# A Mamba and expert block on one core: first chunk's dt repeated by TensorE, first normalisation split in halves, half a gate projection moved forward

### What does this kernel compute?

```python
x = x + conv_ref(_ln_c(x), ...)          # x: (4, 256, 24, 24) f32
t = _to_tokens(x)
t = t + ffn_ref(_ln_t(t), ...)           # 8 experts, 512 tokens, top 2, applied to batch 0's first 512 tokens
x = _from_tokens(t, x)

# conv_ref: pixel shuffle by 2 -> sequences of 1 + 2304 steps, width 64; then a Mamba block:
xz = seq @ in_proj_w.T;  u, z = split(xz)                       # 128 channels each
u = silu(conv4(u) + conv_b)
dt, Bm, Cm = split(u @ x_proj_w.T, [4, 20])                     # 16 states
dt = softplus(dt @ dt_proj_w.T + dt_proj_b);  A = -exp(A_log)
h = exp(dt[:, :, None] * A) * h + (dt * u)[:, :, None] * B[:, None, :]   # along the sequence
y = (h * C).sum(states) + u * D;  out = (y * silu(z)) @ out_proj_w.T
# ffn_ref: gate and up projection of each expert, limited SwiGLU, down projection, weights added up
```

### What does the change do?

There are three parts. First, the repeated dt of chunk 0 no longer goes through HBM: VectorE builds a selection matrix SEL from the identity, TensorE multiplies it with DTS four times (once for each group of 32 channels) into banks of PSUM, and VectorE copies each result to DTREP[0]; C of chunk 0 is written before the repeated dt*u is read, and the counts of the dt store are one lower from then on. Second, the exponential of the first batch's normalisation is taken for each half by itself, the scaling of a half waits for its own one only, and the first u projection waits for one scaled half instead of two. Third, of expert 7's gate projection the first half is issued ahead of expert 5's down projection behind the loop; expert 7's remaining gate half, its up projection and expert 6's down projection keep their order.

```diff
         DD = sb("DD", [P, P])
+        SEL = sb("SEL", [P, NR, 4, 32])
         AVG = sb("AVG", [P, P])
...
         s_rc = [sem(f"c_repeated{p}") for p in range(2)]
-        s_fdt = [sem(f"first_dt_repeated{h}") for h in range(2)]
+        s_sel = sem("selection_made")
+        s_fdp = sem("first_dt_repeated_in_psum")
+        s_fdt = sem("first_dt_repeated")
         s_fdu = [sem(f"first_du_repeated{h}") for h in range(2)]
...
                                  scr_du[k].rearrange("(r d) t -> d r t", r=NR)).then_inc(s_rdu[par], 16)
-                sp.wait_ge(s_odt, 16 * (k + 1))
+                sp.wait_ge(s_odt, 16 * k)
                 passed(sp, s_da, 16 * (k - 1))
...
                 sp.dma_start(scr_du[0], DU[:]).then_inc(s_odu, 16)
-                sp.wait_ge(s_dts, 1)
-                sp.dma_start(scr_dt[0], DTS[:]).then_inc(s_odt, 16)
+                sp.wait_ge(s_c, 1)
+                sp.dma_start(scr_c[0].rearrange("n q t -> q n t"), CROW[:]).then_inc(s_oc, 16)
                 sp.wait_ge(s_odu, 16)
-                sp.wait_ge(s_odt, 16)
                 for h in range(2):
-                    for dst, src, done in ((DUREP, scr_du, s_fdu), (DTREP, scr_dt, s_fdt)):
-                        for n in range(4):
-                            sp.dma_start(dst[0][32 * n:32 * n + 32, 2 * h:2 * h + 2, :],
-                                         src[0][64 * h:64 * h + 64].rearrange("(r d) t -> d r t", r=2)).then_inc(done[h], 16)
-                    if h == 0:
-                        sp.wait_ge(s_c, 1)
-                        sp.dma_start(scr_c[0].rearrange("n q t -> q n t"), CROW[:]).then_inc(s_oc, 16)
+                    for n in range(4):
+                        sp.dma_start(DUREP[0][32 * n:32 * n + 32, 2 * h:2 * h + 2, :],
+                                     scr_du[0][64 * h:64 * h + 64].rearrange("(r d) t -> d r t", r=2)).then_inc(s_fdu[h], 16)
                 sp.wait_ge(s_oc, 16)
...
+            def repeat_dt(r):
+                pe.wait_ge(s_sel, 1)
+                pe.wait_ge(s_dts, 1)
+                if r == 3:
+                    pe.wait_ge(s_fdt, 1)
+                to = (DA[:, 0, :], DA[:, 1, :], YP[:, 0, :], DA[:, 0, :])[r]
+                nc.tensor.matmul(to, SEL[:, r, :, :].rearrange("p a n -> p (a n)"), DTS[:],
+                                 start=True, stop=True).then_inc(s_fdp, 1)
+
             norm(0)
             token(0)
-            pe.wait_ge(s_xn, 2)
+            pe.wait_ge(s_xn, 1)
             u_step(0)
...
             b_step(0)
+            for r in range(NR):
+                repeat_dt(r)
             u_step(1)
...
-            def expert_half(e, which):
+            def expert_half(e, which, halves=(0, 1)):
                 to, s_made = ((GP, s_eg), (UP, s_eu))[which]
-                for m in range(2):
+                for m in halves:
                     if which == 0 and m == 0:
...
+            pe.wait_ge(s_egu[1], 16 * (NE // 2))
+            expert_half(NE - 1, 0, (0,))
             pe.wait_ge(s_bs, NSLOT)
...
             expert_out(NLOOP - 1)
-            pe.wait_ge(s_egu[1], 16 * (NE // 2))
-            expert_half(NE - 1, 0)
+            expert_half(NE - 1, 0, (1,))
             sum_quad(NSLOT - 1)
...
                     nc.scalar.activation(SD[:, h, :], DA[:, h, 0:Q], ACT.Ln, bias=EPS_C[:]).then_inc(s_sd, 1)
-                act.wait_ge(s_sd, 2 * (b + 1))
-                nc.scalar.activation(RS, SD, ACT.Exp, scale=-0.5).then_inc(s_rs, 1)
+                    act.wait_ge(s_sd, 2 * b + h + 1)
+                    nc.scalar.activation(RS[:, h, :], SD[:, h, :], ACT.Exp, scale=-0.5).then_inc(s_rs, 1)
...
                 act.wait_ge(s_du, k + 1)
-                passed(act, s_odt, 16 * k)
+                if k == 1:
+                    act.wait_ge(s_fdp, NR)
+                passed(act, s_odt, 16 * (k - 1))
                 nc.scalar.activation(DTS[:], WD_[:, 0, :], ACT.Copy).then_inc(s_dts, 1)
...
                 if k == 0:
-                    act.wait_ge(s_fdt[r // 2], 64)
+                    act.wait_ge(s_fdt, r + 1)
                 else:
...
                 act.wait_ge(s_var, k + 3)
-                act.wait_ge(s_rs, k + 1)
+                act.wait_ge(s_rs, k + 2)
                 nc.scalar.activation(SDH[:], WD_[:, 0, 0:Q], ACT.Ln, bias=EPS_C[:]).then_inc(s_sd, 1)
...
                 nv = XN[:, b, PAD:PAD + LQ].rearrange("p (h i w) -> p h i w", i=R, w=HW)
-                dve.wait_ge(s_rs, b + 1)
                 dve.wait_ge(s_xc, 2 * (b + 1))
                 for h in range(2):
+                    dve.wait_ge(s_rs, h + 1)
                     rs = RS[:, h, :].rearrange("p (h w) -> p h w", w=HW).unsqueeze(2).to_broadcast([P, 12, R, HW])
...
                 nv = XN[:, b, PAD:PAD + LQ].rearrange("p (h i w) -> p h i w", i=R, w=HW)
-                dve.wait_ge(s_rs, k + 2)
+                dve.wait_ge(s_rs, k + 3)
                 dve.wait_ge(s_xc, 2 * b + h + 1)
...
             nc.vector.tensor_scalar(DD[:], ID, DS, None, ALU.mult).then_inc(s_pre, 1)
+            nc.vector.tensor_copy(SEL[:], ID.rearrange("p (r d) -> p r d", r=NR).unsqueeze(2)
+                                  .to_broadcast([P, NR, 4, 32])).then_inc(s_sel, 1)
             nc.vector.memset(CARRY[:], 0.0).then_inc(s_pre, 1)
...
             token(0)
+            for r in range(NR):
+                dve.wait_ge(s_fdp, r + 1)
+                nc.vector.tensor_copy(DTREP[0][:, r, :], (DA[:, 0, :], DA[:, 1, :], YP[:, 0, :], DA[:, 0, :])[r]
+                                      ).then_inc(s_fdt, 1)
             token(1)
```

### What did one profiled run look like?

How to read it: one execution, slowest core, us unless ns; L and a number is a source line. 1 busy time by engine, 2 the same in 40 slices (tenths; PEclk the granted TensorE clock), 3 DMA queues, 4 the chain that set the end, 5 groups by cost and what they waited for, 6 DMA issues and landing times. The chain is left out here.

```text
span 565.7 us, 6225 instructions
## 1 busy us (share of the span) xinstructions
PE 435.4 (77%) x1612; PEld 179.0 (32%) x1612; DVE 506.8 (90%) x541; ACT 432.4 (76%) x700; POOL 491.3 (87%) x148
## 2 busy tenths in 40 slices
PE   5747586868787778787897888697869795869787
PEld 3413141424233323232333233332323241313233
DVE  3459898989999999999999999999999999987874
ACT  2666969787888897888888888889788979864810
POOL 0039999999999999999999999999999999999430
PEclk9878898979797989797999799979988999979989
DMA  6298491929293838384848575766666675842101
GB/s 227 74 251 229 123 222 58 225 72 193 74 189 93 177 90 184 101 186 113 201 115 195 130 180 138 172 153 158 151 157 163 151 176 134 191 116 66 37 19 48
DMA packets 36810, 81.02 MB, mean 143 GB/s; under 512 B 5216, under 2 KB 7152, under 8 KB 34600
## 3 DMA queue, kind: packets, MB, share of 16 engines
q1 hardware_dynamic: 36632, 80.28, 58.6%
q10 hardware_dynamic: 144, 0.36, 0.2%
HBM read 68.22 MB, written 12.40 MB: 143 GB/s over the span
## 5 line engine op out<-in xcount | busy, mean ns | idle before, releaser
L1219 POOL TENSOR_TENSOR PR<-HS,CREP 128x2048 f32<-128x2048 f32 x72 | 326.3, 4532 | 17.5 <-DVE HS L1049 17.2
L1049 DVE TENSOR_TENSOR_SCAN HS<-DA,CARRY,DB 128x512 f32<-128x512 f32 (+1 forms) x256 | 298.8, 1201 | 10.2 <-ACT DA L783 10.2
L783 ACT ACTIVATE DA<-DTREP,AN 128x512 f32<-128x512 f32 x288 | 195.3, 687 | 76.6 <-DVE HS L1049 72.0
L1232 POOL TENSOR_TENSOR DB<-DUREP,BS 128x1024 f32<-128x1024 f32 x72 | 170.8, 2372 | 34.6 <-DMA DUREP<-scr_du 33.6
L547 PE MATMUL BQ<-U,WB 128*128 128x512 f32 x144 | 86.7, 687 | 50.8 <-DVE DB L1031 50.6
L576 PE MATMUL YP<-PR,PB 128*32 128x512 f32 x576 | 88.5, 678 | 30.1 <-POOL PR L1219 29.9
L1031 DVE TENSOR_TENSOR DB<-DUREP,BQ 128x1024 f32<-128x1024 f32 x72 | 86.1, 1195 | 4.9 <-ACT BS L771 3.5
L1049 DVE TENSOR_TENSOR_SCAN HS<-DA,HINIT,DB 128x512 f32<-128x512 f32 (+1 forms) x64 | 62.6, 996 | 3.7 <-ACT DA L783 3.7
L547 PEld LDWEIGHTS BQ<-U,WB 128*128 128x128 f32 x144 | 25.7, 202 | 86.4 <-DVE DB L1031 79.6
L771 ACT ACTIVATE BS<-BQ 128x512 f32<-128x512 f32 x72 | 42.0, 583 | 2.3 <-PE BQ L547 2.1
L508 PE MATMUL WPU<-XN,WU 128*128 128x256 f32 (+1 forms) x190 | 40.5, 361 | 2.7 <-DVE XN L959 2.7
(11 more groups left out here) (151 smaller groups left out, 471.9 us busy)
## 6 DMA issues: line engine op xcount, KB each, us to landing
DUREP<-scr_du SPq DMA_DIRECT2D x68, 256.0 KB, 4.6
DTREP<-scr_dt SPq DMA_DIRECT2D x68, 256.0 KB, 7.4
CREP<-scr_c SPq DMA_DIRECT2D x68, 256.0 KB, 10.3
scr_du<-DU SPq DMA_DIRECT2D x18, 256.0 KB, 2.0
scr_dt<-DTS SPq DMA_DIRECT2D x18, 256.0 KB, 2.0
GU<-in_gate_up SPq DMA_DIRECT2D x8, 512.0 KB, 10.0
X<-in_x SPq DMA_DIRECT2D x4, 576.0 KB, 7.1
DN<-in_down SPq DMA_DIRECT2D x8, 256.0 KB, 8.6
```

Source lines behind the costliest of these rows:

```text
L783: nc.scalar.activation(DA[:, n % RING_A, :], DTREP[k % 2][:, r, :], ACT.Exp, scale=AN[:, 4 * q + r:4 * q + r + 1]).then_inc(s_da, 1)
L1049: ins = nc.vector.tensor_tensor_scan(H[m % 2][:, r, cols], DA[:, n % RING_A, cols], DB[m % 2][:, r, cols], start[:, at:at + 1], ALU.mult, ...
L1219: nc.gpsimd.tensor_tensor(PR[m % 2][:], H[m % 2][:], CREP[k % 2][:, q, :].unsqueeze(1).to_broadcast([P, NR, T]), ALU.mult).then_inc(s_prod, 1)
L1232: nc.gpsimd.tensor_tensor(DB[m % 2][:, 2:4, :], DUREP[k % 2][:, 2:4, :], BS[m % 2][:].unsqueeze(1).to_broadcast([P, 2, T]), ALU.mult).then ...
```

### How long did it take before?

| what | value |
|---|---|
| time, median of 3 runs | 572.63 us (570.09 to 572.73) |
| the profiled execution's own time | 567.46 us |
| its span | 565.7 us |
| GpSimd (POOL) busy | 491.3 us, 87% |
| VectorE (DVE) busy | 506.8 us, 90% |
| TensorE (PE) busy | 435.4 us, 77% |
| ScalarE (ACT) busy | 432.4 us, 76% |
| granted TensorE clock, mean | 0.912 of full |

### Faster or slower?

Faster: a run takes 1.3% less time than it did.

The changed kernel took 564.25 us (median of 6 runs, 560.7 to 565.01); the kernel before, run beside it, took 570.31 us (568.66 to 572.73). The ratio is 0.9866, with a 95% interval of 0.984 to 0.9892: 1.3% faster, or 7.6 us by the ratio (6.2 to 9.1) and 6.1 us by the two medians. The ratios in this document are estimated over the runs as a whole and are not the quotients of the two medians, from which they differ by up to 0.3%; where the two disagree, the interval says how far either is to be trusted. One of the 13 runs of the kernel before that stand beside the last two experiments took 1378 us; it is in their median of 572.05 us (571.84 without it) and not in their ratios. The forecast was 3.2 us.

What follows compares the result with a forecast made beforehand. GpSimd's products set the pace, so only head and tail count: 1.9 us from the head plus 1.5 from the tail, less 0.2 for copies, takes 572.6 to 569.4 us, range 566.3 to 573.0.

Steps and rivals of the forecast that it cites:

- GpSimd's full queue carries a gain at the head to the end: Head: GpSimd's products fill its time, so the 1.9 us gained before them lasts to the end.
- The wait for the DMA of dt goes away: Head: the third decay no longer waits 3.08 us for repeated dt; it starts near 34.3 us instead of 36.13.
- The u projection starts 2.3 us earlier: Head: u projection begins after one scaled half, at about 14.2 us instead of 16.46.
- Four repeats cost 3.5 us ahead of chunk 1's u projection, so that the first decay comes 1.2 us later: Head: repeats on TensorE cost 3.5 us against 2.3 gained, moving the first decay from 31.75 to about 33.0 us.
- The tail gains one gate half of 1.88 us less 0.2 that sticks out: Tail: one gate half moves into TensorE's 2.66 us idle time, about 0.2 sticking out; gain put at 1.5 us.
- 0.2 us for the copies on VectorE: VectorE: the new copies cost 0.2 us, taken off the summed gain of 3.4 us.
- The strongest way to the slower side, repeats at the lower clock: Head: slow repeats delay chunk 1's u up to 4.7 us, head loses 1.6, total 574.2; chance of slower 0.12.

Runs made afterwards that it cites:

- the last two experiments: The changed kernel with its tail part undone, 567.61 us against 572.05 (ratio 0.9934); and the changed kernel once more, unedited, 564.7 us (ratio 0.9879).

### Why the prediction got the direction and missed the size

The forecast was 3.2 us faster, 569.4 us, in a range of 566.3 to 573.0; measured were 564.25 us and a ratio of 0.9866. **Main cause of the measured gain: two critical stretches became shorter, the head by 3.35 us and the tail by 3.5 us, and in each of them 1.7 us of that is a spell of the lower TensorE clock that went away with an idle gap.** Together that is 6.8 us, inside the 6.2 to 9.1 us of the interval. In the tail the clock's share is shown by a run of its own, in the head it comes out of the sum of starts below. The prediction had the moved work and the removed wait nearly right, and counted the clock's share as zero in the sum. It also started from 572.6 us, the median of three runs, where six gave 570.31: 2.3 of the 5.15 us between 569.4 and 564.25 are that base and not the change.

- *GpSimd's full queue carries a gain at the head to the end.* It did. Both profiled executions of the changed kernel started GpSimd's first product 3.3 to 3.6 us earlier than the kernel before (39.52 and 39.25 us against 42.87), and two more kernels with the old head had it at 43.15 and 43.60, so the head's gain is 3.35 us or somewhat more. The stretch from first to last product scatters between 496.2 and 501.7 us over eight profiles, by as much in kernels that don't touch the head as in those that do, and it was 498.9 and 496.2 us for the same changed kernel.
- *The wait for the DMA of dt goes away.* Right. The three first decays run in a row from 31.56 us; before, the third waited 3.08 us for it and began at 36.13.
- *The u projection starts 2.3 us earlier.* It started 2.0 us earlier (14.54 instead of 16.51), and 2.45 earlier in the run with the normalisation part alone; about right.
- *Four repeats cost 3.5 us ahead of chunk 1's u projection, so that the first decay comes 1.2 us later.* The 3.5 was right, 3.43 measured. **The 1.2 is the step that failed: the first decay came 0.19 us earlier.** The prediction shifted the rest of the old timetable, with chunk 0's C and B projections in it at 1.70 and 1.87 us from start to start. Those were times at a granted clock of 0.50 to 0.65. After the change they took 0.96 us each: 3.57 - 1.92 = 1.65 us. The sum then closes: -1.97 for the earlier start, -1.65 for the clock, +3.43 for the repeats is -0.19, and chunk 1's u projection did move from 25.41 to 25.22 us. So the head gained 3.35 us and not 1.9.
- That the clock went with the idle gap, and not with the repeats, is shown by halves: with the normalisation part alone TensorE's gap was 0.37 us instead of 2.65, and C and B took 0.96 us each with no repeats in the kernel. With the dt part alone the gap was 2.65 us, and a spell came, earlier than before. Over all eight profiles, the four with the gap have a spell between 14 and 26 us and the four without it have none. No run filled the head's gap with useless work, as one did in the tail, so in the head the evidence is that these go together.
- *The tail gains one gate half of 1.88 us less 0.2 that sticks out.* These terms give 1.7 and not the 1.5 that the prediction wrote. The half did move into idle time, and it was worth 1.7: the down projection began 0.67 us after GpSimd's last product instead of 0.61, so almost nothing stuck out. **But the size failed in the same way: 3.5 us instead of 1.5.** The prediction quoted the down projection's 2.71 us at a partly low clock and left it as it was; behind the moved half its two groups took 1.89 and 1.88 us, and from its start to the next group's 3.44 us instead of 5.20, which is 1.76. With a useless copy of the half gate in the gap and nothing moved, the tail was 24.8 us instead of 26.5: the clock's share by itself. With the real move alone and the old head it was 23.05 us.
- *0.2 us for the copies on VectorE.* Nothing of it shows. The last copy started at 25.43 and took 0.69, and the first scan waited for ScalarE until 32.35.
- *The strongest way to the slower side, repeats at the lower clock.* The prediction asked whether the clock would fall on the new work, and never whether the change would lift it off the old. The repeats ran at the full clock in every kernel that had them, also where the gap ahead was as long as before.
- *The parts together.* The DMA wait and the first decay guard the same drive, and one part alone moves only one of them: with the normalisation alone the first product came at 41.06, with dt alone at 43.06, with both at 39.3 to 39.5, and 42.87 before. Both together give 3.35 us where the single ones give 1.8 and nothing. The timed runs don't show this: by their ratios the single parts gained 3.1 and 2.3 us and both together 3.8, with intervals of 1.4 us or more to either side.

The Trainium skill, "TensorE: Matmul & The Clock Gate", section "HAM oscillation — how this bites in real kernels", has TensorE fall back to its slow clock when it waits between stretches of work, so that the next stretch starts slow. In this case the traces agree that the gap matters: filling a gap of 2.66 us ended the slow groups behind it, in three kernels of three, and the three other kernels profiled beside the kernel before, with that gap kept, had 26.3 to 26.5 us of tail. They differ from the page in when the clock falls: in the kernel before it did so inside the first group behind the tail's gap, granted 0.97 from 538 to 541 us and 0.59 from 541 to 545, and in the head only after the whole u projection had run at the full clock. The same page's section "Part 1: The HAM clock gate (the "warmup" mystery)" calls the window in which activity is watched free-running, so that the place of a change of clock varies from run to run. The traces agree: behind the same gap of 2.65 us the spell lay at 22 to about 25.4 us in the kernel before and in the two with only the tail edited, and inside the projection at 16.64 us with the dt part alone.

### What carries over to other kernels?

Before shifting a timetable, mark which of its rows ran at the lower clock: their durations can depend on the idle time ahead of them, and not on the work alone. Filling a gap near a head or tail where each step waits for the last can so be worth more than the moved work, by up to the difference between the levels for what follows (here 1.7 us each). Where two things guard one step, price them together; here one alone brought the first product forward by 1.8 us and the other by nothing, both by 3.35. And compare profiles by stretches between landmarks, since the stretch in the middle differed by 2.7 us between two executions of the same kernel.

### What did the runs show of the hardware that was not expected?

- Useless work made TensorE faster: four instructions more, of 1.96 us, in an idle gap shortened the stretch behind it by 1.7 us.
- A spell of the lower clock isn't bound to a place in the program. With the same gap ahead it hit the C and B projections in three kernels (1.76 and 2.04 us in the kernel before) and the u projection in a fourth (3.86 us instead of 2.42), and cost 1.65 and 1.4 us.
- Some spells cost nothing. In every profile another one begins between 30 and 41 us, and from the second drive to the first product it is 5.50 us in the kernel before and in the changed one alike.
- GpSimd is busy 99% of the time from 44 to 500 us, and still its pace varies with the clock of TensorE: in five of eight profiles two slots took 8.0 to 8.2 and 7.8 to 7.9 us instead of 6.8 and 6.9 to 7.0, the five in which an earlier slot had a granted clock of 0.60 to 0.62. That one causes the other was not tested.
